# A mixture of expert weights summed in another order: W1 of a block beside W2 of the block before it

### What is the reference?

```python
h = relu(einsum('bsh,oh->bso', x, gate_w1) + gate_b1)
g = (einsum('bso,eo->bse', h, gate_w2) + gate_b2).mean(axis=1)
mW1 = W1 + einsum('be,efh->bfh', g, TW1)
mb1 = b1 + g @ Tb1
mW2 = W2 + einsum('be,ehf->bhf', g, TW2)
mb2 = b2 + g @ Tb2
u = gelu(einsum('bsh,bfh->bsf', x, mW1) + mb1[:, None, :])
out = einsum('bsf,bhf->bsh', u, mW2) + mb2[:, None, :]
```

### What was edited?

VectorE finishes W1 of block 0, then sums b1 alone. From block 1 on, W1 of block f takes turns with W2 of block f-1, and W1 is finished first; W2 of the last block takes turns with b2, after the loop. For blocks 0 and 1 (`ALONE = 2`) ScalarE and GpSimd do nothing: VectorE adds experts 6 and 7 itself, the last of them straight into `w`. The counts on the semaphores follow (`sums_of`).

```diff
-    SUMS = E - 1
+    ALONE = 2
...
+        def sums_of(blocks):
+            return (E - 1) * blocks + min(blocks, ALONE)
...
+            def first_part(f):
+                return tw_s[f % RING][:, :, 0:W1], sum1_set, sums_of(f)
+
+            def second_part(f):
+                return tw_s[f % RING][:, :, W1:], sum2_set, sums_of(f)
+
+            def completed(f, part, to, read, reads):
+                of, done, first = part
+                if f < ALONE:
+                    summed((part,), E - 1, E - 2)
+                    dve.wait_ge(done, first + E - 1)
+                    wait(dve, read, reads)
+                    dve.scalar_tensor_tensor(out=to, in0=of[:, E, :], scalar=g_s[:, E - 1:E], in1=of[:, 0, :],
+                                             op0=ALU.mult, op1=ALU.add).then_inc(done, 1)
+                else:
+                    dve.wait_ge(pair_set, f - ALONE + 1)
+                    dve.wait_ge(done, first + E - 2)
+                    wait(dve, read, reads)
+                    dve.tensor_tensor(to, of[:, 0, :], of[:, E - 1, :], ALU.add).then_inc(done, 1)
+
+            def first_weights(f):
+                completed(f, first_part(f), w[:, f % SPLIT, 0:W1], u_mm, GPB * (f - SPLIT + 1))
+
+            def second_weights(f):
+                completed(f, second_part(f), w[:, f % SPLIT, W1:], o_mm, f - SPLIT + 1)
...
-            weights(0)
-            summed(((b1_s[:, :, :], b1_set, 0), (b2_s[:, :, :], b2_set, 0)), E)
+            dve.wait_ge(tw_in[0], 16)
+            summed((first_part(0),), E - 2)
+            first_weights(0)
+            summed(((b1_s[:, :, :], b1_set, 0),), E)
             for f in range(1, FT):
-                weights(f)
+                dve.wait_ge(tw_in[f % RING], 16 * (f // RING) + 16)
+                summed((first_part(f), second_part(f - 1)), E - 2)
+                first_weights(f)
+                second_weights(f - 1)
+            summed((second_part(FT - 1), (b2_s[:, :, :], b2_set, 0)), E - 2)
+            second_weights(FT - 1)
+            summed(((b2_s[:, :, :], b2_set, 0),), E, E - 2)
...
-            for f in range(FT):
-                pool.wait_ge(scaled_set, 2 * f + 2)
+            for f in range(ALONE, FT):
+                pool.wait_ge(scaled_set, 2 * (f - ALONE) + 2)
...
-            scaled(0)
-            scaled(1)
```

More of the change, by code:

```diff
@@ L1501, in _ @@
             for f in range(EARLY, FT):
-                wait(sp, sum1_set, SUMS * (f - RING + 1))
-                wait(sp, sum2_set, SUMS * (f - RING + 1))
+                wait(sp, sum1_set, sums_of(max(0, f - RING + 1)))
+                wait(sp, sum2_set, sums_of(max(0, f - RING + 1)))
                 sp.dma_start(tw_s[f % RING][:, :, :], tw[f]).then_inc(tw_in[f % RING], 16)
@@ L1513, in _, with summed @@
         def _(dve):
-            def summed(parts, experts):
-                for e in range(experts):
+            def summed(parts, experts, first_expert=0):
+                for e in range(first_expert, experts):
                     for of, done, first in parts:
@@ L1591, in hidden @@
             def hidden(f):
-                pe.wait_ge(sum1_set, SUMS * (f + 1))
+                pe.wait_ge(sum1_set, sums_of(f + 1))
                 wait(pe, u_set, GPB * (f - 1))
@@ L1601, in output @@
                 pe.wait_ge(u_set, GPB * (f + 1))
-                pe.wait_ge(sum2_set, SUMS * (f + 1))
+                pe.wait_ge(sum2_set, sums_of(f + 1))
                 for k in range(OT):
```

### What does the profiler show before the change?

One profiled execution on the slowest core, in us unless ns is written; L12 is line 12 of the kernel. 1 busy time (PEld: TensorE's weight loads), 2 busy tenths in 40 slices (PEclk: granted clock), 3 DMA queues, 4 the chain that ended last, 5 costly groups with the idle time before them and its releaser, 6 DMA issues. The chain is left out here.

```text
span 994.0 us, 15300 instructions; the slowest of 8 cores (983.4 to 994.0 us)
## 1 busy us (share of the span) xinstructions
PE 884.1 (89%) x6028; PEld 486.5 (49%) x6028; DVE 580.1 (58%) x953; ACT 338.6 (34%) x601; POOL 366.4 (37%) x209
## 2 busy tenths in 40 slices
PE   3999997788888889889999887999899958999997
PEld 3777886555555534334444443444334423444443
DVE  6434201788888718356467777778316159877661
ACT  2232222333343301301456543566640323322320
POOL 3121111454545305501355945766760013321210
PEclk9999999799999989989899977999999979999999
DMA  8111002800000124731742500600019059999801
GB/s 208 41 54 53 22 1 50 269 4 23 24 30 29 34 65 138 191 84 35 189 141 81 120 2 2 128 2 2 2 62 370 1 185 327 345 337 346 315 0 42
DMA packets 30375, 108.18 MB, mean 109 GB/s; under 512 B 7456, under 2 KB 7840, under 8 KB 28256
## 3 DMA queue, kind: packets, MB, share of 16 engines
q1 hardware_dynamic: 30304, 107.21, 35.2%
HBM read 95.53 MB, written 11.67 MB: 108 GB/s over the span
## 5 line engine op out<-in xcount | busy, mean ns | idle before, releaser
L1116 DVE TENSOR_REDUCE c_neg_max<-c_ps_max 128x1 f32<-128x1024 f32 x128 | 150.1, 1215 | 69.7 <-PE c_ps_max L1345 69.0
L1262 ACT ACTIVATE c_pt<-c_ps_s 128x512 f32<-128x512 f32 x256 | 139.1, 595 | 108.0 <-PE c_ps_s L1319 96.0
L1047 POOL TENSOR_TENSOR c_pt_pair<-c_pt 128x2048 f32<-128x2048 f32 x32 | 146.0, 4574 | 43.0 <-ACT c_pt L1262 43.0
L1596 PE MATMUL f_bank<-c_f_xnt,f_w 128*128 128x512 f32 x256 | 115.8, 606 | 12.8 <-DVE f_w L1531 12.8
L1520 DVE SCALAR_TENSOR_TENSOR c_f_tw<-c_f_tw,f_g 128x512 f32<-128x512 f32 (+1 forms) x192 | 108.3, 634 | 0.4
L1319 PE MATMUL c_ps_s<-c_qs,c_ks 100*128 100x512 f32 x256 | 98.1, 459 | 7.5 <-ACT c_pt L1262 5.4
L1563 POOL TENSOR_TENSOR c_f_tw<-c_f_tw 128x768 f32<-128x768 f32 x16 | 40.2, 2516 | 151.4 <-ACT c_f_tw L1573 151.4
L1345 PE MATMUL c_ps_max<-c_ks,c_qs 98*128 98x512 f32 x256 | 78.9, 429 | 9.2 <-DVE c_neg_max L1116 5.0
L1596 PEld LDWEIGHTS f_bank<-c_f_xnt,f_w 128*128 128x128 f32 x256 | 49.7, 195 | 75.9 <-issue 70.6
L1319 PEld LDWEIGHTS c_ps_s<-c_qs,c_ks 100*128 100x128 f32 x256 | 45.9, 198 | 79.1 <-ACT c_pt L1262 53.5
L295 PE MATMUL t_bank<-t_xnt_hi,t_w_hi 128*128 128x512 f32 x192 | 76.7, 400 | 3.6 <-DVE kq L241 2.1
(11 more groups left out here) (176 smaller groups left out, 1339.3 us busy)
## 6 DMA issues: line engine op xcount, KB each, us to landing
c_f_tw<-in_tw SPq DMA_DIRECT2D x16, 3456.0 KB, 35.0
t_stage<-in_wqkv SPq DMA_DIRECT2D x12, 512.0 KB, 3.6
c_ks<-k_hi SPq DMA_DIRECT2D x8, 512.0 KB, 7.4
c_qs<-q_hi SPq DMA_DIRECT2D x16, 256.0 KB, 11.4
t_xin<-in_x SPq DMA_DIRECT2D x4, 512.0 KB, 8.6
a_xs<-in_x SPq DMA_DIRECT2D x8, 256.0 KB, 2.9
a_wo_s<-in_wo SPq DMA_DIRECT2D x8, 256.0 KB, 7.0
ahead<-in_ctx_t SPq DMA_DIRECT2D x1, 2048.0 KB, 14.0
```

The costliest lines, as they stand in the source:

```text
L1047: pool.tensor_tensor(pt_pair[:, n % 2, :, :], pt[:, (i - 1) % 4, :, :], pt[:, i % 4, :, :], ALU.add).then_inc(pair_set, 1)
L1116: dve.tensor_reduce(neg_max[:, u:u + 1], ps_max[u % 2][:, :, :].rearrange("p t n -> p (t n)"), AX.X, ALU.max, negate=True).then_inc(c_max, 1)
L1262: act.activation(pt[:, i % 4, h, :], ps_s[h % 2][:, :], ACT.Exp, scale=SCALE).then_inc(exp_set, 1)
L1596: i = pe.matmul(bank[4 + GPB * (f % 2) + h][:, :], w[:, f % SPLIT, t * P:(t + 1) * P], xnt[:, t, h * GT:(h + 1) * GT], start=t == 0, stop= ...
```

### What were the times without the change?

| | |
|---|---|
| median of 2 runs | 994.56 us (994.14 to 994.99) |
| profiled execution | 995.8 us |
| its span, slowest core (core 5) | 994.0 us (cores 983.4 to 994.0 us) |
| TensorE busy over the span | 884.1 us (89%) |
| VectorE busy over the span | 580.1 us (58%) |
| gate values ready, first expert sum starts | 807.19 us |
| last output product ends | 988.13 us |

### Did it help?

The kernel now needs 0.68% less time.

The changed kernel takes 988.37 us (median of 32 runs) against 994.14 us (median of 31 runs). The ratio is 0.9932, 95% interval 0.9918 to 0.9946, so 0.7% or about 6.8 us faster (5.4 to 8.2 us); the two medians, which are over all runs, differ by 5.8 us. The prediction was 987.8 us.

A forecast was written before the change was run, and what follows sets the result against it. The prediction took TensorE to bound the feed-forward stage, with only the ramp able to give time. Block 1's 5.1 us and the clock's 1.9 us made about 7 us, hence 987.8 us, range 985.8 to 990.3.

The forecast's parts named there:

- Block 0 starts 2.1 us earlier: Block 0's hidden products: eight sums of 0.79 us without GpSimd take 6.3 us; start near 813.55 instead of 815.67.
- Block 1 starts 5.1 us earlier: Block 1's hidden products: only b1's sums precede its W1 sums; start near 823.1 instead of 828.22, 5.1 us earlier.
- The clock holds after a shorter gap, 1.9 us: Block 1's hidden products: gap shrinks from 4.00 to about 1 us, clock expected to hold, returning most of 1.96 us.
- The feared case: Stage start: earlier, broken start keeps first two hidden products and first output at lower clock; block 2 at 847.9, kernel 1002 us.

### Why was the prediction right?

The main cause is the order. At the start of the feed-forward TensorE waits twice, each time for VectorE's sums: 8.8 us before the hidden products of block 0 and 4.00 us before those of block 1. Before the change VectorE summed W2 of block 0 by itself between the two, 3.5 us. After it, W2 of block 0 takes turns with W1 of block 1, in the place that W2 of block 1 had, and these twelve sums take 6.4 us as before. The stage, from the gate's addition to the last output product, fell from 181.12 to 174.56 us, 6.56 us on every core, of the 6.8 us by which the kernel is faster. With the new order alone, and the last two experts of all blocks still on ScalarE and GpSimd, it was 175.78 to 176.78 us: the order alone gives 4.3 to 5.3 us.

The forecast added two terms, 5.1 us by which block 1 starts earlier and 1.9 us of the clock; the earlier start of block 0 is contained in the first. The mechanism was right, and both terms were somewhat too large:

- **Block 0 starts 2.1 us earlier** because eight unstretched sums are shorter than six of which two are held up by GpSimd. Measured: 2.07 us. This is real but not a gain by itself: with VectorE alone on the first two blocks and the old order, block 0 began just as early, and the stage took 181.64 to 183.14 us, longer than before. TensorE only waited longer in front of block 1, 5.8 to 6.3 us instead of 4.0.
- **Block 1 starts 5.1 us earlier.** Measured: 4.87 us. The step that was too small is the bias sums: eight dependent ones were estimated at 0.2 us each, 1.6 us in all, and took 2.04 us, of which shorter steps beside it gave back 0.2 us. So b1 apart from b2 saves hardly anything: with both summed together again in the changed kernel, the stage was 174.73 to 174.75 us, 0.2 us longer.
- **The clock holds after a shorter gap, 1.9 us.** Measured: block 1's products took 7.13 instead of 8.83 us, and the first output products followed 6.97 instead of 8.66 us after block 1's start: 1.69 us. The forecast's 1.96 us, of which it took most, set the 8.83 us that these products last against the 6.87 us from the start of one block's hidden products to what follows them; at the higher clock they last 7.03 to 7.13 us by the same measure. Before, the granted clock fell to 0.50, the lower of its two levels, after TensorE had stood still for 4.00 us; after a gap of 0.20 us it stayed at 1.00. That the gap is the reason is shown by the old kernel with five extra products put into the gap: the products of block 1 took 7.03 us at a clock of 1.00, and on the one core where the extra ones fitted the end came 1.67 us sooner. On the other five cores read, they ran past the gap by some 1.65 us, and the end came 0.1 to 0.2 us sooner. The Trainium skill, "TensorE: Matmul & The Clock Gate", section "HAM oscillation — how this bites in real kernels", tells of a kernel whose matmuls restart at the lower clock after each wait for data; these rows agree, with the fall about 0.6 us after block 1's products began (an estimate from the 0.71 granted from 828 to 830 us).

4.87 and 1.69 us make the 6.56 us, against the 7 us of the forecast. One reading in it was wrong, without consequence for the sum: the gap before block 1 was put at about 1 us and is 0.20 to 0.38 us where there is one, and two cores have none. Block 0's products start earlier but run longer at the lower clock, 9.38 to 9.55 us against 8.55 on the core that the forecast read, so TensorE ends them almost when VectorE is done. For the clock this was luck: what it does after a gap of 1 us no run shows. It held after every gap up to 0.54 us, the longest with b1 and b2 summed together again, and fell after gaps of 2.38 to 2.49 us, which three cores of the kernel before had, just as after 4.00 us. From the size of the gap, quicker sums between block 0 and block 1 alone could now return no more than 0.4 us; that wasn't tried.

VectorE alone on the first two blocks, on top of the new order, gives the rest, 1.2 to 2.2 us (175.78 to 176.78 less 174.56). Its price and its worth both lie in GpSimd. One pair of 128x768 stretches one of VectorE's sums by about 1.4 us: 0.75 to 2.18 us in block 0 before; 0.75 to 2.17 us in block 1 when the first two blocks were summed alone in the old order, because there block 2's pair came just in time to hit the last sum. On one core of that kernel the pair began 0.10 us after this sum had begun; the sum kept its 0.75 us, and block 1 began 1.4 us sooner than on the others. The Trainium skill, "SBUF — State Buffer", section "Who interferes with whom", says that a VectorE instruction with two SBUF inputs contends with a GpSimd instruction that reads SBUF; the trace agrees, with one stretched sum to each pair in the rows read here. In the changed kernel block 2's pair stretches a sum as well, but W1 of block 2 is still written 1.0 us before TensorE begins with it. Whether one block alone would do as well as two was not tried.

The feared case, that an earlier but broken start leaves the clock low through two blocks and the first output, did not happen: the first output products ran at 1.00 on all cores of the changed kernel.

### What carries over to other kernels?

Where one engine feeds another at the start of a stage, list all that the feeder does before the second delivery, and move out what is first needed later; delivering the first piece sooner was worth nothing here while the second came no sooner. Then look at what a shorter gap does to the clock: here 1.7 of 6.56 us came from it. And check where an engine that shares memory with the feeder will land once its own trigger comes earlier: one pair held up the path by 1.4 us in one order, and in the other it was hidden by a lead of 1.0 us.

### What did the runs show of the hardware that was not expected?

Small dependent sums on VectorE cost nearly what twice as many alternated ones do: eight sums of 128x16, each waiting for the one before, took 2.04 us (0.255 us each); with eight of 128x2 put between them by turns, the sixteen took 2.22 us (0.139 us each). For wider sums alternating saves less: dependent sums of 512 columns start 0.79 us apart and those of 256 columns 0.52 us apart, 7.8 us for six of each, while the twelve alternated took about 6.4 us.

The first block's products, always started after a still TensorE, took 8.5 to 8.6, 9.1 to 9.6 or 10.1 to 10.2 us, depending on when the clock rose: in the kernel before about 2.9 us after they began on core 5 (8.55 us in all) and about 6.2 us after on core 4 (10.16 us). With the new order alone this moved the end of the stage by 1.0 us between cores of one execution.
